# Spiral scans around two attention layers: queries projected once and copied by transfers, the softmax shift turned by one product

### What is the reference?

```python
def scan(g):                      # cells in spiral order, each one reads its neighbours
    for ci, ni, nm, nc in path:
        local = g[:, ci, :]
        neigh = (g[:, ni, :] * nm[None, :, None]).sum(axis=1) / nc
        u = concatenate([local, neigh], axis=-1)
        y = tanh(u @ w1 + b1) @ w2 + b2
        g = g.at[:, ci, :].set(local + y[:, None] * w_y[None, :])

def attention(x):                 # x: (64, 1024, 128), q and k have 16 channels
    q, k, v = x @ Wq + bq, x @ Wk + bk, x @ Wv + bv
    attn = softmax(einsum('bnd,bmd->bnm', q, k), axis=-1)
    return gamma * einsum('bnm,bmc->bnc', attn, v) + x      # gamma only in layer 1
```

### Which lines change?

The queries are projected once per image instead of once for each half of the partitions: partitions 0 to 63 get the first 512 cells, 64 to 127 the second, and two transfers copy each to the other half of the partitions, so that the upper half holds the two halves of the cells in swapped order. The shift of an image is turned by one product to 16 rows in PSUM, copied to SBUF, stored to a DRAM row, and loaded from there into rows 54 and 55 of the queries by three transfers; VectorE's two additions into the queries fall away. The steps at which the parts of a job run are laid out anew, and the loop starts one job earlier. The window of the arena grows from 432 to 464 cells (arena from 480 to 512).

```diff
-WINDOW = 5 * CHUNK - 48
+WINDOW = 5 * CHUNK - 16
...
+def queries_at(g, h):
+
+    return h if g == 0 else 1 - h
...
+    shift_row = [nc.dram_tensor(f"shift_row{n}", [2, CELLS], F32, kind="Internal").ap() for n in range(2)]
...
-    k = [sb(f"k{n}", [P, BANK], F32R) for n in range(3)]
+    k = [sb(f"k{n}", [P, BANK], F32R) for n in range(DEEP)]
...
-    shift = [sb(f"shift{n}", [P, 2, STRIP], F32R) for n in range(2)]
-    wq_rows = [sb(f"wq_rows{n}", [P, P]) for n in range(LAYERS)]
+    shift = [sb(f"shift{n}", [P, 2 * MT], F32R) for n in range(2)]
+    turned = [sb(f"turned{n}", [2 * MT, P]) for n in range(2)]
+    wq_rows = [sb(f"wq_rows{n}", [P, ROW_GROUP]) for n in range(LAYERS)]
     wk_rows = [sb(f"wk_rows{n}", [P, ROW_GROUP]) for n in range(LAYERS)]
...
+        def swap_queries(i):
+
+            if is_job(i):
+                sp.wait_ge(q_ready, i + 1)
+                for g in range(2):
+                    sp.dma_start(q[i % 3][ROW_GROUPS[g], half(1)].bitcast(F32),
+                                 q[i % 3][ROW_GROUPS[1 - g], half(0)].bitcast(F32)).then_inc(q_swapped[i % 2], 16)
+
+        def store_shift(i):
+            if is_job(i):
+                sp.wait_ge(shift_turned, i + 1)
+                positive(sp, shift_placed[i % 2], 48 * (i // 2))
+                sp.dma_start(shift_row[i % 2].rearrange("a (m p) -> (a m) p", p=P), turned[i % 2][:]
+                             ).then_inc(shift_stored[i % 2], 16)
+
+        def place_shift(i):
+            if is_job(i):
+                sp.wait_ge(shift_stored[i % 2], 16 * (i // 2 + 1))
+                for g, h in ((0, None), (1, 0), (1, 1)):
+                    rows = slice(g * ROW_GROUP + TOP_ROW, g * ROW_GROUP + TOP_ROW + 2)
+                    cells_of = slice(0, CELLS) if h is None else half(h)
+                    sp.dma_start(q[i % 3][rows, slice(0, CELLS) if h is None else half(queries_at(g, h))].bitcast(F32),
+                                 shift_row[i % 2][:, cells_of]).then_inc(shift_placed[i % 2], 16)
 
...
-            for j in range(-3, JOBS + 1):
+            for j in range(-4, JOBS + 1):
                 for s in range(MT):
                     if s == 2:
                         store_image(j - 1)
-                    if s == 4:
+                    if s == 3:
                         load_image(j + 3)
+                    if s == 5:
+                        store_shift(j + 1)
+                    if s == 6:
+                        place_shift(j + 1)
+                    if s == 7:
+                        swap_queries(j + 3)
...
-            first, second = (shift[i % 2][:, :, r + TOP_ROW:r + TOP_ROW + MT].rearrange("p h (m a) -> p h m a", a=2)
-                             for r in (0, ROW_GROUP))
-            value = ratio[:].rearrange("p (h m) -> p h m", h=2)
+            high, low = shift[i % 2][:, 0:MT], shift[i % 2][:, MT:2 * MT]
...
-            positive(pool, shift_rows, 2 * (i - 1))
-            nc.gpsimd.tensor_copy(first[:, :, :, 0], value).then_inc(log_turn, 1)
-            nc.gpsimd.tensor_copy(second[:, :, :, 0], value).then_inc(log_turn, 1)
-            pool.wait_ge(log_turn, turn + 12)
-            nc.gpsimd.tensor_tensor(first[:, :, :, 1], value, first[:, :, :, 0], ALU.subtract
-                                    ).then_inc(log_turn, 1)
-            nc.gpsimd.tensor_tensor(second[:, :, :, 1], value, first[:, :, :, 0], ALU.subtract
-                                    ).then_inc(shift_ready, 1)
+            positive(pool, shift_rows, i - 1)
+            nc.gpsimd.tensor_copy(high, ratio[:]).then_inc(log_turn, 1)
+            pool.wait_ge(log_turn, turn + 11)
+            nc.gpsimd.tensor_tensor(low, ratio[:], high, ALU.subtract).then_inc(shift_ready, 1)
...
-        for j in range(-2, JOBS + 1):
+        for j in range(-3, JOBS + 1):
             for s in range(MT):
                 split_probs(j, 2 * s + 1)
-                if s == 5:
+                if s == 2:
                     log_sums(j + 1)
...
-        def split_queries(i, h):
+        def split_queries(i):
 
             if is_job(i):
                 n = job_layer(i)
-                dve.wait_ge(q_raw, 2 * i + h + 1)
-                nc.vector.tensor_scalar(q[i % 3][:, half(h)], misc_ps, low_rows["q"][:], low_bias["q"][n][:],
+                dve.wait_ge(q_raw, i + 1)
+                nc.vector.tensor_scalar(q[i % 3][:, half(0)], misc_ps, low_rows["q"][:], low_bias["q"][n][:],
                                         ALU.mult, ALU.add).then_inc(q_high, 1)
-                dve.wait_ge(q_high, 2 * i + h + 1)
-                nc.vector.scalar_tensor_tensor(q[i % 3][:, half(h)], misc_ps, bq_rows[n][:], q[i % 3][:, half(h)],
+                dve.wait_ge(q_high, i + 1)
+                nc.vector.scalar_tensor_tensor(q[i % 3][:, half(0)], misc_ps, bq_rows[n][:], q[i % 3][:, half(0)],
                                                ALU.add, ALU.subtract).then_inc(q_ready, 1)
 
-        def place_shift(i, h):
-
-            if is_job(i):
-                dve.wait_ge(shift_rows, 2 * i + h + 1)
-                nc.vector.tensor_tensor(q[i % 3][:, half(h)], misc_ps, q[i % 3][:, half(h)], ALU.add
-                                        ).then_inc(shift_placed, 1)
+        def take_shift(i):
+
+            if is_job(i):
+                dve.wait_ge(shift_rows, i + 1)
+                positive(dve, shift_stored[i % 2], 16 * (i // 2))
+                nc.vector.tensor_copy(turned[i % 2][:], misc_ps[0:2 * MT, 0:P]).then_inc(shift_turned, 1)
 
...
-            row_maximum(j + 1 + (s + 3) // MT, (s + 3) % MT)
+            row_maximum(j + 1 + (s + 6) // MT, (s + 6) % MT)
+            if s == 2:
+                guess_log(j + 1)
+            if s == 3:
+                low_values(j + 1)
             if s == 5:
-                guess_log(j + 1)
-            if s == 1:
-                split_keys(j + 2)
-            if s in (2, 3):
-                split_queries(j + 2, s - 2)
+                take_shift(j + 1)
+            if s == 6:
+                split_keys(j + 3)
             if s == 7:
-                place_shift(j + 1, 0)
-            if s == 0:
-                place_shift(j, 1)
+                split_queries(j + 3)
             round_probs(j, 2 * s + 1)
-            if s == 6:
-                low_values(j + 1)
 
...
-            row_sums(j + 1 + (s + 2) // MT, (s + 2) % MT)
+            row_sums(j + 1 + (s + 5) // MT, (s + 5) % MT)
             exponentials(j, 2 * s)
             exponentials(j, 2 * s + 1)
-            if s == 5:
+            if s == 2:
                 shrink_sums(j + 1)
-            if s in (5, 6):
-                values(j + 1, s - 5)
+            if s in (1, 3):
+                values(j + 1, s // 2)
 
...
-            if n == 0:
-                pe.wait_ge(shift_placed, 2 * i + h + 1)
+            if u == 0:
+                pe.wait_ge(shift_placed[i % 2], 48 * (i // 2 + 1))
             positive(pe, probs_ready, UNITS * i + u - 1)
-            nc.tensor.matmul(keys_ps[g], k[i % 3][ROW_GROUPS[g], tile(m)], q[i % 3][ROW_GROUPS[g], half(h)],
-                             start=True, stop=True).then_inc(keys_ready, 1)
+            nc.tensor.matmul(keys_ps[g], k[i % DEEP][ROW_GROUPS[g], tile(m)],
+                             q[i % 3][ROW_GROUPS[g], half(queries_at(g, h))], start=True, stop=True).then_inc(keys_ready, 1)
 
         def row_energies(i, m):
             if not is_job(i):
                 return
             if m == 0:
                 pe.wait_ge(k_ready, i + 1)
-                pe.wait_ge(q_ready, 2 * i + 1)
-            if m == MT // 2:
-                pe.wait_ge(q_ready, 2 * i + 2)
+                pe.wait_ge(q_ready, i + 1)
+                pe.wait_ge(q_swapped[i % 2], 32 * (i // 2 + 1))
             positive(pe, row_summed, MT * i + m - 1)
+            h, r = m // (MT // 2), m % (MT // 2)
             for g in range(2):
-                mm = nc.tensor.matmul(rows_ps[m % 2][:, half(g)], q[i % 3][ROW_GROUPS[g], tile(m)],
-                                      k[i % 3][ROW_GROUPS[g], :], start=True, stop=True)
+                mm = nc.tensor.matmul(rows_ps[m % 2][:, half(g)],
+                                      q[i % 3][ROW_GROUPS[g], tile(queries_at(g, h) * MT // 2 + r)],
+                                      k[i % DEEP][ROW_GROUPS[g], :], start=True, stop=True)
             mm.then_inc(rows_ready, 1)
 
...
-            positive(pe, q_ready, 2 * i)
-            positive(pe, shift_placed, 2 * (i - 1))
+            positive(pe, q_ready, i)
+            positive(pe, shift_turned, i - 1)
             for g in range(2):
                 mm = nc.tensor.matmul(misc_ps[ROW_GROUPS[g], :], wk_rows[job_layer(i)][:], x[i % DEEP][:, half(g)],
                                       start=True, stop=True)
             mm.then_inc(k_raw, 1)
 
-        def project_queries(i, h):
+        def project_queries(i):
             if not is_job(i):
                 return
-            if h == 0:
-                pe.wait_ge(k_ready, i + 1)
-            else:
```

(84 more changed lines are left out.)

### What did one profiled run look like?

One profiled execution on the slowest core, in us unless ns is written; L12 is line 12 of the kernel. 1 busy time (PEld: TensorE's weight loads), 2 busy tenths in 40 slices (PEclk: granted clock), 3 DMA queues, 4 the chain that ended last, 5 costly groups with the idle time before them and its releaser, 6 DMA issues.

```text
span 4920.0 us, 58630 instructions
## 1 busy us (share of the span) xinstructions
PE 4626.7 (94%) x17960; PEld 2484.7 (51%) x17960; DVE 3785.9 (77%) x7132; ACT 2869.6 (58%) x5225; POOL 2307.7 (47%) x4230
## 2 busy tenths in 40 slices
PE   6997996999999999999999999999999998997996
PEld 2454754455555555555555555555555553444754
DVE  4885876788888778887788788888787885885876
ACT  1222321777777777777777777777777773222322
POOL 3453431455555555555555555555555555453431
PEclk8998998899999999999999999999999999998998
DMA  6677636011111111111111111111111413596836
GB/s 127 69 78 84 105 52 60 26 43 43 43 41 41 39 43 43 43 44 43 43 42 39 42 43 43 44 43 43 43 39 39 98 39 77 49 94 78 102 64 43
DMA packets 471719, 273.28 MB, mean 56 GB/s; under 512 B 437360, under 2 KB 438640, under 8 KB 471408
## 3 DMA queue, kind: packets, MB, share of 16 engines
q1 hardware_dynamic: 471408, 269.54, 29.9%
HBM read 135.29 MB, written 134.22 MB: 55 GB/s over the span
## 4 chain that ended last, share of the span: by engine, by line
PE 67%; POOL 12%; DVE 8%; issue 6%; DMA 3%; SPq 2%; ACT 1%; DVEq 0%; POOLq 0%; ACTq 0%
PE psum L953 15%; PE psum L896 8%; PE psum L887 7%; PE psum L877 7%; PE psum L925 6%; PE psum L983 6%; PE psum L961 4%; PE psum L959 4%; PE psum L958 4%; POOL probs_low L534 3%; PE psum L1011 3%; PE psum L938 3%; PE psum L972 3%; DVE x L774 2%; SPq L402 2%
## 5 line engine op out<-in xcount | busy, mean ns | idle before, releaser
L534 POOL TENSOR_TENSOR probs_low<-shared,probs_high 128x512 fp32r<-128x512 f32 x1024 | 1308.8, 1278 | 1430.6 <-DVE probs_high L755 1430.6
L717 DVE TENSOR_REDUCE top<-psum 128x1 f32<-128x1024 f32 x1024 | 1253.6, 1224 | 572.0 <-PE psum L938 571.6
L823 ACT ACTIVATE shared<-psum 128x512 f32<-128x512 f32 x2048 | 1110.1, 595 | 383.7 <-PE psum L925 375.9
L828 ACT ACTIVATE psum<-psum,top 128x1024 f32<-128x1024 f32 x1024 | 1112.9, 1087 | 368.5 <-DVE top L717 368.5
L813 ACT ACTIVATE shared<-psum,b_col 128x320 f32<-128x320 f32 (+10 forms) x744 | 413.0, 566 | 1164.8 <-PE psum L887 1150.3
L953 PE MATMUL psum<-shared 128*128 128x512 f32 x2048 | 1087.8, 613 | 1.1 <-issue 0.7
L525 POOL TENSOR_TENSOR shared<-arena 128x32 f32<-128x32 f32 (+6 forms) x1230 | 564.7, 490 | 940.7 <-PE psum L887 763.8
L958 PE MATMUL psum<-probs_high,v_high 128*128 128x512 f32 x1024 | 813.9, 795 | 0.0
L887 PE MATMUL psum<-shared,w_sum 128*128 128x320 f32 (+10 forms) x1488 | 533.4, 481 | 126.2 <-DVE shared L680 90.5
L877 PE MATMUL psum<-arena,w_own 128*128 128x320 f32 (+12 forms) x1672 | 528.0, 443 | 31.0 <-DMA arena<-x_cells 29.0
L896 PE MATMUL psum<-shared,w2wy 128*128 128x320 f32 (+10 forms) x1488 | 519.8, 472 | 14.3 <-ACT shared L813 7.8
(11 more groups left out here) (74 smaller groups left out, 4934.0 us busy)
## 6 DMA issues: line engine op xcount, KB each, us to landing
x<-layer_out SPq DMA_DIRECT2D x128, 512.0 KB, 3.3
layer_out<-x SPq DMA_DIRECT2D x128, 512.0 KB, 2.6
arena<-x_cells SPq DMA_DIRECT2D x8, 1520.0 KB, 11.1
layer_out<-arena SPq DMA_DIRECT2D x8, 1520.0 KB, 21.1
arena<-layer_out SPq DMA_DIRECT2D x8, 1520.0 KB, 11.0
y_cells<-arena SPq DMA_DIRECT2D x8, 1520.0 KB, 22.2
arena<-x_cells SPq DMA_DIRECT2D x4, 1504.0 KB, 19.0
layer_out<-arena SPq DMA_DIRECT2D x4, 1504.0 KB, 19.3
```

What stands on the lines that cost most here:

```text
L534: nc.gpsimd.tensor_tensor(probs_low[n % 2][:], probs[u % PROBS], probs_high[n % 2][:], ALU.subtract).then_inc(probs_split, 1)
L717: nc.vector.reduce_max(top[i % 2][:, m:m + 1], rows_ps[m % 2][:], AX_X, negate=True).then_inc(row_max, 1)
L823: nc.scalar.activation(probs[u % PROBS], keys_ps[u % 2], ACT.Exp).then_inc(probs_ready, 1)
L828: nc.scalar.activation(rows_ps[m % 2][:], rows_ps[m % 2][:], ACT.Exp, bias=top[i % 2][:, m:m + 1], accum_out=total[i % 2][:, m:m + 1]).the ...
```

### What were the times without the change?

| | before |
| --- | --- |
| median of 3 runs | 4900.87 us (4898.67 to 4903.14) |
| the profiled execution | 4921.94 us, span 4920.0 us |
| busy over the span: PE, DVE, ACT, POOL | 94%, 77%, 58%, 47% |
| granted TensorE clock, mean of the span | 0.977 |
| DMA landing, median: x<-layer_out, layer_out<-x (512 KB) | 3.3 us, 2.6 us |
| DVE L717 (row maximum) | x1024, mean 1224 ns |
| ACT L828 (row sums), L823 (exponentials) | x1024, mean 1087 ns; x2048, mean 595 ns |
| DVE L736 and L739 (queries split), L746 (shift added into the queries) | means 801, 751 and 680 ns |
| POOL L534 (low part of the probabilities) | x1024, mean 1278 ns |

### What happened to the run time?

Change in run time: -2.6%.

The changed kernel takes 4771.67 us (median of 4 runs, 4769.31 to 4775.19) against 4902.01 us for the one before on the same chip: a ratio of 0.9736, interval 0.9721 to 0.975. It is 130 us faster, half of what was forecast, and just outside the range.

A forecast was written before the change was run, and what follows sets the result against it. TensorE was taken to bound the attention stage. From 4901 us: 280 saved on its products, plus 40 late split, 25 queue delay, 8 pipeline fill, minus 30 arena, gives 4664; likeliest 4650, 8 in 10 between 4580 and 4765.

The forecast's parts named there:

- TensorE sets the pace: Attention stage: TensorE, busy 1622 of 1650 us, limits the time, so work taken off it comes off the time.
- Queries projected once: Attention stage, TensorE: two query products of 0.96 us become a pair taking 1.01 us, gaining about 0.9 us per image.
- One product for the shift: Attention stage, TensorE: two 0.50 us halves and a 0.40 us wait become about 0.1 us, gaining 1.3 us per image.
- The wait for GpSimd's low part: Attention stage: the probabilities' split, queued behind the logarithm's chain on GpSimd, may come some 0.3 us late, 40 us in all.
- The transfers of swapped queries and shift: Attention stage: store, then load, two transfers of 3 us, expected to fit into three steps, about 9 us.
- The strongest way to a slower kernel: Attention stage: store, load and waits take 12 us or more; each image waits some 3 us for its shift; about 4990 us.
- One delay behind the second scan's early chunk loads: Attention stage: swapped queries or shift transfers delayed once while the second scan's first chunks fill the queue, about 25 us.
- Filling the pipeline: Pipeline fill: costs about 8 us more.
- The larger arena: Both scans: five chunks in the window rather than four remove part of TensorE's waits for chunks and GpSimd's sums, 30 us.

### Why was the prediction wrong?

The forecast was 4650 us, 250 us faster; measured were 130. The main cause of the shortfall is one wait that the forecast had named and sized at 0.3 us, 40 us in all: it costs 1.02 us for each of the 128 images, 130 us. GpSimd subtracts to get the low part of the probabilities, which TensorE's mix needs, and the twelve small operations of the logarithm now stand right before that subtraction in its program. They run 3.65 us (2500.51 to 2504.16) while the subtraction's input is ready 1.4 us before the subtraction can start. Cutting them in two, with the subtraction in between, made the changed kernel 129 us faster and TensorE busy 1998 of 2000 us.

Point by point:

- That TensorE sets the pace, and that work taken off it comes off the time, was right: with the wait gone TensorE was busy 1998 of 2000 us in the middle of the attention stage.
- Queries projected once: forecast 0.9 us per image, measured 0.69. A step with a query product was 0.85 us longer than a bare one (3.27 against 2.42 us) and there were two; the new step is 1.01 us longer (3.42 against 2.41). The start of the next product, which the forecast read, overstates the old cost: the mix product behind the query product took 0.46 us (2507.28 to 2507.74) and 0.56 in a bare step (2512.86 to 2513.42), so 0.1 us was given back one product later. Reading from step to step counts that.
- One product for the shift: forecast 1.3 us with the wait, measured 1.1. The old pair made its steps 1.36 us longer, wait included, the new product takes 0.25, not 0.1. Products together: 1.8 us instead of 2.2, or about 50 us less over 128 images than forecast: a second, smaller part of the shortfall.
- The wait for GpSimd's low part: forecast 0.3 us, measured 1.02. This is the step that failed. The forecast had the chain of the logarithm's small operations start at step 2, but did not set its 3.65 us against the time that is left until TensorE needs the next subtraction. The trace of the kernel before already had the price. There the chain began at 2518.40 and the product that needs the low part behind it at 2524.22, 5.82 us later, enough for the chain's 3.84 and the subtraction's 1.28 (it ended at 2523.52); GpSimd's and TensorE's rows before:

```profile
2518.40 0.20 POOL L547 TENSOR_TENSOR ratio<-shrink,total 128x8 f32<-128x8 f32 x1
...
2522.24 1.28 POOL L534 TENSOR_TENSOR probs_low<-shared,probs_high 128x512 fp32r<-128x512 f32 x1
```

```profile
2524.22 0.40 PE L961 MATMUL psum<-probs_low,v_high 128*128 128x512 f32 x1
```

After the change the same distance is 4.18 us (2500.51 to 2504.69, where TensorE's idle time begins), with shorter steps around it, and chain and subtraction need 4.9.

- The transfers of swapped queries and shift were said to fit into three steps: right. No wait for them shows in the trace between 1500 and 3500 us; the store of the shift landed in 1.3 us (median). The strongest way to a slower kernel, 12 us of store and load, did not occur: the shift row was issued at 2508.10, its three loads at 2509.46, and TensorE took up the next image's key energies, which need them, at 2515.39 without a wait. The 4990 us put on that case do not follow from its terms: a wait of 3 us against 2.2 gained is 0.8 us for each of 128 images on top of 4901, about 5003 us.
- One delay behind the second scan's early chunk loads, forecast 25 us: 25.5 us in the trace, with TensorE's clock at its lower level for a moment after. With the seven chunk loads issued one per image the changed kernel gained 29 us. So the size held, but not the path: the forecast had the swapped queries or the shift come late, and it was an image load. Before, that load was issued five steps ahead of the key projection that reads the image; now it is three, and in the kernel before with the larger arena alone, which also issues seven chunk loads at once, no such wait appeared.
- Filling the pipeline, forecast 8 us: from the first scan's last product to the first mix product it took 71.4 us before and 69.4 after, so nothing was lost.
- The larger arena, forecast 30 us: 63 us when it is the only change, about 50 inside the changed kernel. The forecast read the wrong waits. The 29.0 us for chunks and the 20.0 us for GpSimd's sums both stand in the first 70 us of the scan, where no arena helps: they are 38.3 and 17.1 us after the change. It overlooked a wait of 35.4 us in mid-scan behind VectorE's sums, which waited 36.7 us for GpSimd's, which waited 42.6 us for a chunk.

The measured sum: 0.77 us x 128, about 99 us, gained per image (25.16 to 24.39 us in the middle of the stage, taken for all 128, an estimate); 57 to 63 in the scans; 29 lost at the early chunk loads. That makes 127 to 133 us, against 130 measured. The 57 are the 50 us of the arena inside the changed kernel and the 7 us by which the stall grew with it. The two traces differ by 150 us: 80.5 from the attention stage's first mix product to its last (3214.7 against 3134.2), 63.5 in the scans, and the rest before and after. What made the profiled execution before 20 us slower than its median stays open.

On the cast: in the image's one step where the subtraction of GpSimd runs late, VectorE's cast of the probabilities (fp32 in SBUF to SBUF) takes 1.32 us instead of 0.42 and ends 0.29 us after the subtraction does. With the operations cut in two its mean over the kernel fell from 526 to 420 ns. The Trainium skill, in "SBUF — State Buffer", section "SBUF: two separate sides", says that GpSimd and a VectorE operation in a two-port mode (or, under conditions, with two SBUF inputs) share one pair of ports, and that whichever starts first keeps it for the whole instruction. The trace agrees in time, though it does not show the cast's mode: the cast begins 0.24 us after the subtraction and does not end before it. It shows the other way round too: in the kernel before, a small operation of GpSimd that began 0.08 us after such a cast took 0.40 us instead of 0.20 and ended 0.06 us after it; in the changed kernel one takes 0.49 us and also ends 0.06 us after the cast beside it. The slow cast was a by-product and not the cause, as the 0.76 us wait ends with the subtraction that ran first. The slowed small operation is part of the chain: the next one starts 0.57 us after it instead of 0.28, so by estimate some 0.29 us of the wait are its doing; no run removes it alone.

### What carries over to other kernels?

When work moves to another step, compare the whole program order of every engine with the new places, and not that of the busiest one alone: a chain of tiny operations on a half-idle engine is as long as its sum, and whatever stands behind it in program order is late by that much. Cut such a chain where the next urgent instruction has its data. Bulk prefetches on the queue that also feeds each iteration should be issued one per iteration, and a wait that names a compute engine is followed back to the transfer behind it before a larger buffer is priced.

### What did the runs show of the hardware?

- Products of 64 output columns in the two halves of the array, 512 fp32 columns each, took 1.01 us for both, and one product of 128 output columns 0.96 us to the start of the next, or 0.85 from step to step. Each of the pair's four records lasts 592 to 643 ns, about as long as one of 128 columns (mean 645), and the four are done in 1.08 us: the pair runs side by side. So, by estimate, halving the output columns saves time only with a second product beside it; a 64-column product alone was not timed.
- Twelve operations on 128 x 8 elements take 3.65 us on GpSimd, 0.30 us each on average. Most are busy 0.20 us; one takes 0.49 us (2502.29 to 2502.78), where a cast of VectorE runs at the same time (2502.30 to 2502.72). One operation on 128 x 512 takes 1.28 us.
- Issuing seven loads of 1.5 MB with runs of at most 384 bytes (96 cells of 4 bytes) kept the issuing queue for 28.57 us, 4 us each, while the same load issued alone, one per image, took 0.60 us, and the image's store right behind it then 1.3 to 3.6 us instead of 0.35. The Trainium skill's "DMA: Bandwidth & Descriptors", section "Queues, rings and completion order", says that descriptors on a ring are consumed in order; that fits what the trace shows: the image's store was issued only at 3739.82 us, when the issuing of the seven (from 3711.21) was over, and the load that waits for this store went out 10.8 us later, where such a store lands in 2.6 us in the median. Spreading the chunks by image removed the stall.
- After 25.48 us without a product TensorE came back at the lower of its two levels (1.2 GHz, where 2.4 is the other): the key projection took 1.98 us instead of 1.08, and the granted clock averaged 0.63 in the 10 us from 3750 us and 1.00 in the next 10.
